# The query buffer zeroed by six SBUF-to-SBUF transfers instead of twelve ScalarE instructions

### Which function is being tuned?

```python
# x, ctx: (32, 64, 128) f32, i.e. 2048 tokens of width 128
xn = _layernorm(x)
q, k, v = xn @ Wq.T, ctx @ Wk.T, ctx @ Wv.T      # 16 heads of width 8, rotary on q and k
attn = softmax(q @ k.T / sqrt(8))                # per batch and head, 64 x 64
x = x + (attn @ v) @ Wo.T
x = x + moe(_layernorm(x))                       # 16 experts, top 2 of 4 groups, and a shared expert
```

### Which lines change?

A region of the key stacks that is not in use yet, `stk[:, 2:4]`, is zeroed by the first ScalarE instruction. SyncE then copies it six times into the halves of the three slots of `QM`, on the queue that it uses for everything else, behind the loads of inputs and weights and ahead of the loads of the third and fourth group of the context. The twelve ScalarE instructions are gone, and the first store of stacks into the borrowed region waits for all six transfers.

```diff
+            sp.wait_ge(zeros_ready, 1)
+            half = NS * TG * BT // 2
+            for q in range(QR):
+                for h in range(2):
+                    sp.dma_start(QM[:, q, half * h:half * h + half].rearrange("p m h q -> p (m h q)"),
+                                 stk[:, 2:4].rearrange("p g s m -> p (g s m)")).then_inc(qm_zero[q], 16)
             load_c(2)
             load_c(3)
             for g in range(QR):
...
-                sp.wait_ge(qm_zero, ZP * (min(g, QR - 1) + 1))
-                if g >= QR:
+                if g < QR:
+                    sp.wait_ge(qm_zero[g], 16 * 2)
+                else:
...
         @block.scalar
         def _(act):
             a_ = nc.scalar
+            a_.memzero(stk[:, 2:4].rearrange("p g s m -> p (g s m)").bitcast(F32)).then_inc(zeros_ready, 1)
             a_.memzero(Vh[:].rearrange("p t n w -> p (t n w)").bitcast(F32)).then_inc(vh_zero, 1)
...
                 act.wait_ge(stackT_done, i + 1)
+                if i == 2 * TG:
+                    for q in range(QR):
+                        act.wait_ge(qm_zero[q], 16 * 2)
...
-            def zero_qm(i):
-
-                n = NS * TG * BT // ZP
-                q, k = i // ZP, slice(n * (i % ZP), n * (i % ZP + 1))
-                a_.memzero(QM[:, q, k].rearrange("p m h q -> p (m h q)").bitcast(F32)).then_inc(qm_zero, 1)
...
-                for i in met(s, "zero_qm", ZP * QR):
-                    zero_qm(i)
```

More of the change, by code:

```diff
@@ L66 @@
 RT = TG * max(n for _, n in ROUTE)
-ZP = 4
 STORE_LAG = 12
@@ L89 @@
     "store_y": 48, "hi_probs": 23, "store_x1": 27, "store_yT": 26, "store_x2": 30, "store_stacks": 7,
-    "weights_hi": 10, "hi_parts": 4, "hi_g": 44, "zero_qm": 0, "store_cT": 42,
+    "weights_hi": 10, "hi_parts": 4, "hi_g": 44, "store_cT": 42,
     "route2": 36, "norm": 0, "rotate": 3, "find_max": 16, "divide": 25, "route4": 37, "norm2": 29,
@@ L200, in program @@
         stored = [sem(f"stored{n}") for n in range(2)]
-        qm_zero = sem("qm_zero")
+        zeros_ready = sem("zeros_ready")
+        qm_zero = [sem(f"qm_zero{q}") for q in range(QR)]
         ex_zero = sem("ex_zero")
```

### What does the profiler show before the change?

How to read it: one execution, slowest core, us unless ns; L and a number is a source line. 1 busy time by engine, 2 the same in 40 slices (tenths; PEclk the granted TensorE clock), 3 DMA queues, 4 the chain that set the end, 5 groups by cost and what they waited for, 6 DMA issues and landing times.

```text
span 232.1 us, 4679 instructions
## 1 busy us (share of the span) xinstructions
PE 181.4 (78%) x1504; PEld 138.4 (60%) x1504; DVE 173.2 (75%) x453; ACT 158.8 (68%) x318; POOL 149.4 (64%) x183
## 2 busy tenths in 40 slices
PE   0667655967696997868777979974799999999952
PEld 0545534846465766646676756853567868885831
DVE  4699999997697895446987795999868567746831
ACT  8897999795697799998525934672456665646531
POOL 1747579978099799999964365452475656647570
PEclk9997999797999799796555779999999999999997
DMA  6940150505015000000000233304041272145401
GB/s 209 346 177 1 47 82 12 88 10 89 4 20 77 4 4 3 3 3 0 1 6 0 88 99 93 90 7 137 22 138 69 64 214 90 54 140 156 150 8 45
DMA packets 29768, 16.54 MB, mean 71 GB/s; under 512 B 18784, under 2 KB 25072, under 8 KB 29744
## 3 DMA queue, kind: packets, MB, share of 16 engines
q1 hardware_dynamic: 29744, 16.25, 25.7%
HBM read 12.90 MB, written 1.18 MB: 61 GB/s over the span
## 4 chain that ended last, share of the span: by engine, by line
PE 32%; DVE 27%; POOL 18%; issue 8%; DMA 6%; ACT 4%; SPq 2%; POOLq 1%; DVEq 0%; ACTq 0%
PE ps L1158 7%; POOL shared L514 6%; PE ps L1159 6%; PE ps L1160 6%; DVE G L956 3%; DVE mx L826 3%; POOL Gl L539 3%; POOL rs L470 3%; PE ps L1082 2%; DVE U L949 2%; PE ps L1204 2%; PE ps L1056 2%; DVE yt L844 2%; POOL rstd L521 1%; DMA QM<-stq 1%
## 5 line engine op out<-in xcount | busy, mean ns | idle before, releaser
L539 POOL TENSOR_TENSOR Gl<-G,Gh 128x512 fp32r<-128x512 f32 x36 | 51.9, 1447 | 41.7 <-ACT Gh L697 37.3
L514 POOL TENSOR_TENSOR shared<-shared 128x1024 f16<-128x1024 f32 x16 | 34.0, 2129 | 8.2 <-ACT shared L642 8.1
L697 ACT CAST Gh<-G 128x512 fp32r<-128x512 f32 x36 | 22.2, 618 | 23.5 <-DVE G L956 19.5
L949 DVE SCALAR_TENSOR_TENSOR U<-ps,pb,sil 128x512 f32<-128x512 f32 x32 | 23.8, 745 | 17.1 <-POOL Gl L539 13.3
L685 ACT ACTIVATE sil<-ps,pb 128x512 f32<-128x512 f32 x36 | 24.7, 687 | 17.3 <-PE ps L1160 15.0
L956 DVE TENSOR_TENSOR G<-W,U 128x512 f32<-128x512 f32 x32 | 30.2, 945 | 4.1 <-DMA W<-c_rows 2.9
L826 DVE TENSOR_REDUCE mx<-ps 128x8 f32<-128x512 f32 x32 | 20.9, 689 | 6.0 <-PE ps L1056 5.7
L634 ACT ACTIVATE shared<-ps 128x512 f32<-128x512 f32 x32 | 17.7, 593 | 4.6 <-PE ps L1082 3.2
L1158 PE MATMUL ps<-x2h,w3h 128*128 128x512 f32 x36 | 14.7, 407 | 5.5 <-DVE U L949 3.9
L470 POOL TENSOR_TENSOR rs<-rt 128x256 f32<-128x256 f32 x16 | 11.6, 727 | 10.4 <-DVE rt L791 10.2
L1158 PE MATMUL ps<-Gh,w2h 128*128 128x512 f32 x36 | 15.0, 417 | 2.8 <-POOL Gl L539 2.8
(11 more groups left out here) (130 smaller groups left out, 559.8 us busy)
## 6 DMA issues: line engine op xcount, KB each, us to landing
W<-c_rows SPq DMA_DIRECT2D x64, 128.0 KB, 2.9
QM<-stq SPq DMA_DIRECT2D x16, 128.0 KB, 3.7
shared<-in_w SPq DMA_DIRECT2D x3, 576.0 KB, 6.5
xs<-in_x SPq DMA_DIRECT2D x4, 256.0 KB, 5.9
cs<-in_ctx SPq DMA_DIRECT2D x4, 256.0 KB, 4.2
out<-ob SPq DMA_DIRECT2D x4, 256.0 KB, 3.0
pa<-in_a SPq DMA_DIRECT2D x1, 512.0 KB, 4.8
QM<-mneg SPq DMA_DIRECT2D x16, 4.0 KB, 1.8
```

What stands on the lines that cost most here:

```text
L514: g_.tensor_tensor(Pl[:, i % 2], P32[:, i % 2], Ph[:, i % RP], ALU.subtract).then_inc(pl_ready, 1)
L539: g_.tensor_tensor(Gl[:, u % 2], G32[:, u % 2], Gh[:, u % 3].bitcast(F32), ALU.subtract) \
L697: a_.copy(Gh[:, u % 3], G32[:, u % 2]).then_inc(gh_ready, 1)
L949: v_.scalar_tensor_tensor(out=dst[:, u % 2], in0=bank(pair_of(u)[0] + 1), scalar=pb[:, B_B3 + j:B_B3 + j + 1], in1=sil[:, u % 2], op0=ALU. ...
```

### How long did it take before?

| | |
|---|---|
| time, median of 3 runs | 234.5 us (233.96 to 234.9) |
| profiled execution, its time | 233.9 us |
| profiled execution, its span | 232.1 us |
| TensorE busy | 181.4 us (78%) |
| VectorE busy | 173.2 us (75%) |
| ScalarE busy | 158.8 us (68%) |
| GpSimd busy | 149.4 us (64%) |
| moved by DMA | 16.54 MB |
| zeroing of QM on ScalarE | 12 instructions of 128x1024 words, median 1064 ns, from 6.2 to 34.1 us |

### What happened to the run time?

Slower: a run takes 2.2% more time than it did.

The changed kernel takes 240.31 us (median of 4 runs, 237.93 to 241.92), the kernel before on the same chip 234.23 us. The ratio is 1.0224, with a 95% interval of 1.0126 to 1.0322: slower, by about 5.2 us. The ratios here leave out runs more than 1.5% above the fastest of their kernel and the medians don't, so a ratio isn't always the quotient of two medians. The profiled execution spans 237.5 us against 232.1 us.

What follows compares the result with a forecast made beforehand. The prediction took ScalarE and VectorE as nearly equally loaded in the projection stage, with VectorE packed. It summed 234.5 - 1 + 6 = 239.5 us, slightly more if SBUF-to-SBUF transfers are slower, and said 240.0 us, range 235.8 to 247.

Steps and rivals of the forecast that it cites:

- The queue keeps order, and the load lands at about 31 us: Projection stage: the third context group's load, issued at 12.6 us, waits behind the six zero transfers and lands at about 31 us.
- Zeros at the best rate of the input loads, 415 GB/s: SyncE's queue after the inputs: 6.3 MB of zeros at 415 GB/s take 15.2 us, from 15 to about 30 us.
- TensorE stalls for 5.5 to 6 us: Projection stage: TensorE needs the third context group to turn tile 8, so its late landing stalls it 5.5 to 6 us.
- The whole pipeline shifts by the stall of 6 us: From tile 8 on: engines run in program order and VectorE is packed, so little is caught up; 6 us added.
- The zeroings off ScalarE gain 1 us: Projection stage, about 6 to 45 us: removing twelve zeroings, 12.8 us of ScalarE, gains only 1 us as VectorE stays packed.

### Why was the prediction right, and which of its terms were not?

The main cause of the loss: the load of the third context group stands in SyncE's queue behind six zero transfers of 1.05 MB each. It is issued at 12.0 us and lands at 30.9 us instead of 15.8, TensorE turns tile 8, the first of that group, at 31.04 instead of 24.42 us, and all that VectorE does from there shifts by about 4.5 us. With that load put ahead of the zeros, all 6.3 MB still moving, the ratio to the kernel before is 0.9983 (0.9939 to 1.0027) against 1.0224 (1.0126 to 1.0322) for the change.

- **The queue keeps order, and the load lands at about 31 us: right.** It landed at 30.9 us. With five transfers ahead instead of six it landed at 28.1 us, and with none at 15.1 us, and tile 8 wasn't held up. The Trainium skill, "DMA: Bandwidth & Descriptors", section "Queues, rings and completion order", has it that each DMA engine takes the descriptors of one queue in ring order; these three landings agree.
- **Zeros at the best rate of the input loads, 415 GB/s: right, a little high.** The mean over 14.4 to 30.0 us was 407 GB/s; most slices had 410 to 430, the last two 362 and 310.
- **TensorE stalls for 5.5 to 6 us: right.** It stood idle for 5.68 us, and ScalarE took tile 8's turned copy, by which the forecast had measured, at 31.74 instead of 25.72 us, 6.0 us later.
- **The whole pipeline shifts by the stall of 6 us: the mechanism right, the size wrong.** The term was mis-sized: VectorE, which sets the pace, shifted by 4.5 us at 33 us and 4.6 us at the first scores. The forecast gave it no credit for TensorE's lead. VectorE had work in hand when TensorE stopped; in three kernels with a stall (six transfers ahead of the load, five ahead, and none but a late issue), 2.1 us of TensorE's lateness never reached it. The start of tile 8's turning was 6.6 us late, and 6.6 less 2.1 is 4.5.
- **The zeroings off ScalarE gain 1 us: wrong, they gain nothing.** With the load put ahead of the zeros, ScalarE ran up to 2.4 us ahead and VectorE 0.25 us, as much as its first input load was shorter (2.70 against 2.96 us). With the zeroings kept and only the load late, VectorE was ahead by 0.18 us too. The forecast had itself found two rounds of nearly equal length, 2.78 us on ScalarE and 2.73 us on VectorE with its statistics, and VectorE packed; its 1 us is worked out from no row. VectorE was busy for 11.2 of every 12 us from 12 to 48 us and shows no wait for ScalarE there, so what ScalarE fell behind never reached it.
- **Not foreseen: 0.7 us or so after 180 us.** VectorE's shift goes from 4.3 to 5.0 us in two waits for the transfers of the routing rows, and the span is 5.4 us longer in all. No run shows whether that belongs to the change; a drift of that kind was there too in the profile of the kernel with the load put first, which has no stall.

So the sum of 240 us came close to 240.31 by errors that cancel in part: a gain of 1 us that isn't there and a late drift of 0.7 us that wasn't counted, against a shift 1.5 us too large. The range and the direction are owed to the mechanism, the closeness of the number in part to luck.

### What carries over to other kernels?

A bulk transfer that nobody is waiting for must not be issued ahead of a small load that someone is: the load lands later by the bytes ahead over the rate (here 2.5 to 2.8 us for each 1.05 MB, 15.1 us in all), and the cost is that, less the time that it lay ready before its first use (here 8.6 us) and what the pacing engine has in hand (here 2.1 us). With the load of the third group put first, that of the fourth waited behind the zeros in its place and landed at 32.4 us, 2.6 us before its first use, and cost nothing. Moving work off an engine gains only if the pacing engine waits for it; look at the idle time of the pacing engine, not at the busy share of the one relieved. An engine that reads as idle by "issue" just before its first use of a loaded tile may be waiting for that load, as here, where it started 0.1 us after the landing with five and with six transfers ahead.

### What was not expected of the hardware?

- Copies from SBUF to SBUF in rows of 8 KB ran at a mean of 407 GB/s beside busy engines, and the same VectorE instruction kept its time under them (the rotary product took 0.42 to 0.43 us before, with the transfers and without them).
- TensorE's granted clock was 0.68 over 24 to 36 us of the changed kernel, against 1.00 in the same stretch before. The pair of 128x256 projections took 1.06 us at 23.70 us, before the stall, after steps in which TensorE had waited 1.2 to 2.1 us at a time; it took 1.06 us again at 31.92 us, after the 5.68 us of idling, and 0.60 us at 36.57 us, when work had come without long waits since 31.04 us. These are the two levels, 1.2 and 2.4 GHz. The low level has a part in the loss. From tile 8's turning at 31.04 us to the end of the projections behind it TensorE took 1.94 us; the same four steps took 1.08 us in the kernel before, at the higher level:
```profile
44.77 0.31 PE L1018 MATMUL ps<-pa,xh 128*128 128x128 f32 x1
44.91 0.27 PE L1019 MATMUL ps<-pa,cs 128*128 128x128 f32 x1
45.02 0.39 PE L1027 MATMUL ps<-pa,xcT 128*128 128x128 f32 x2
45.25 0.60 PE L1028 MATMUL ps<-pa,xcT 128*128 128x256 f32 x2
```
VectorE waited 0.86 us for just these projections before its rotary product at 33.02 us. So, as an estimate from these rows, 0.8 to 0.9 us of the shift of 4.5 us is owed to the low clock, in all three kernels with a stall alike (each has that wait of 0.86 us); no run separates it.
